# A graph attention layer whose first norm is transposed by DMAs and VectorE instead of TensorE

**Profiler page.** How to read it: one execution, slowest core, us unless ns; L and a number is a source line. 1 busy time by engine, 2 the same in 40 slices (tenths; PEclk the granted TensorE clock), 3 DMA queues, 4 the chain that set the end, 5 groups by cost and what they waited for, 6 DMA issues and landing times.

```text
span 724.2 us, 22087 instructions
## 1 busy us (share of the span) xinstructions
PE 712.9 (98%) x7500; PEld 696.7 (96%) x7500; DVE 605.5 (84%) x2161; ACT 487.8 (67%) x1575; POOL 283.5 (39%) x328
## 2 busy tenths in 40 slices
PE   8899999999999999999999999999999999999998
PEld 8789999999999999999999999999999999999997
DVE  4899888888787988878888787988878888877874
ACT  3587767676577775667676577775667676667731
POOL 1353543324443234443324443234443324443310
PEclk8999999999999999999999999999999999999999
DMA  9101111001111011111001111011111101110000
GB/s 288 41 23 38 53 52 53 30 22 50 51 51 51 24 45 33 51 51 51 27 24 51 51 51 51 23 44 34 51 51 51 24 27 52 37 38 31 17 16 30
DMA packets 37539, 33.23 MB, mean 46 GB/s; under 512 B 2304, under 2 KB 37120, under 8 KB 37504
## 3 DMA queue, kind: packets, MB, share of 16 engines
q1 hardware_dynamic: 36416, 31.74, 14.4%
q10 hardware_dynamic: 1088, 1.05, 0.4%
HBM read 24.39 MB, written 8.39 MB: 45 GB/s over the span
## 4 chain that ended last, share of the span: by engine, by line
PE 94%; DVE 2%; DMA 1%; SPq 1%; issue 1%; POOL 0%; ACT 0%; DVEq 0%; POOLq 0%; ACTq 0%
PE step L163 30%; PE mlp L168 25%; PE att L366 7%; PE mix L168 6%; PE mix L163 6%; PE att L168 6%; PE att L357 5%; PE mix L377 4%; PE step L393 3%; PE step L331 2%; DMA x_in<-in_x_dram 1%; SPq L194 1%; DVE sneg L798 1%; POOL prob L269 0%; DVE probT L809 0%
## 5 line engine op out<-in xcount | busy, mean ns | idle before, releaser
L269 POOL TENSOR_TENSOR prob<-prob,rinv 128x512 f32<-128x512 f32 x128 | 130.4, 1041 | 371.7 <-DVE rinv L805 371.6
L651 ACT ACTIVATE prob<-sneg,mneg 128x128 f32<-128x128 f32 x512 | 198.3, 390 | 5.1 <-DVE mneg L798 3.5
L168 PE MATMUL mlp<-w_lo,h_hi 128*128 128x256 f32 x512 | 145.8, 285 | 0.0
L168 PE MATMUL mlp<-w_hi,h_lo 128*128 128x256 f32 x512 | 142.9, 279 | 0.0
L168 PE MATMUL mlp<-w_hi,h_hi 128*128 128x256 f32 x512 | 142.9, 279 | 0.0
L643 ACT ACTIVATE h<-step,bias_col 128x256 f32<-128x256 f32 x192 | 78.8, 472 | 80.4 <-DVE h_lo L747 45.2
L798 DVE CUSTOM_DVE_ANT_0 sneg<-att,edge_bias 128x128 f32<-128x128 f32 x512 | 114.5, 284 | 0.3 <-issue 0.2
L163 PE MATMUL step<-n2T_hi,w_lo 128*128 128x256 f32 x384 | 110.2, 287 | 0.0
L747 DVE TENSOR_TENSOR h_lo<-h,h_hi 128x512 fp32r<-128x512 f32 x128 | 99.5, 777 | 12.8
L163 PE MATMUL step<-n2T_hi,w_hi 128*128 128x256 f32 x384 | 107.4, 280 | 0.0
L163 PE MATMUL step<-n2T_lo,w_hi 128*128 128x256 f32 x384 | 107.1, 279 | 0.0
(11 more groups left out here) (115 smaller groups left out, 1888.4 us busy)
## 6 DMA issues: line engine op xcount, KB each, us to landing
x_in<-in_x_dram SPq DMA_DIRECT2D x32, 256.0 KB, 2.7
x_res<-in_x_dram SPq DMA_DIRECT2D x32, 256.0 KB, 2.7
out_dram<-y SPq DMA_DIRECT2D x32, 256.0 KB, 2.2
adj_in<-in_adj_dram SPq DMA_DIRECT2D x32, 128.0 KB, 2.5
w_raw<-in_L_gnn_w_dram SPq DMA_DIRECT2D x2, 1024.0 KB, 12.2
wq_raw<-in_L_gnn_wq_dram ACTq DMA_DIRECT2D x1, 256.0 KB, 3.9
wk_raw<-in_L_gnn_wk_dram ACTq DMA_DIRECT2D x1, 256.0 KB, 4.2
wv_raw<-in_L_gnn_wv_dram ACTq DMA_DIRECT2D x1, 256.0 KB, 5.4
```

The lines of the kernel that those rows point to most:

```text
L168: mm = nc.tensor.matmul(psum, l, r[:, k, :], start=first and t == 0, stop=last and t == 2, skip_group_check=skip)
L269: pool.tensor_tensor(prob[:, j, heads, :], prob[:, j, heads, :], rinv[:, j, heads].unsqueeze(2).to_broadcast([P, 4, P]), ALU.mult).then_in ...
L651: e = act.activation(prob[:, j, hh, :], sneg[:, j, hh, :], ACT.Exp, bias=mneg[:, j, hh:hh + 1], scale=-1.0, accum_out=lsum[:, j, hh:hh + 1])
```

**Starting point.**

- time, median of 3 runs: 724.63 us (724.52 to 725.0)
- the profiled execution, its own time: 725.99 us
- its span: 724.2 us
- PE busy: 712.9 us (98%)
- DVE busy: 605.5 us (84%)
- ACT busy: 487.8 us (67%)
- POOL busy: 283.5 us (39%)
- granted clock of TensorE, mean: 0.992
- chain that ended last: PE 94%, DVE 2%, DMA 1%
- DMA queue of SyncE: 36416 packets, 31.74 MB, 14.4% of 16 engines' span

**Reference program.**

```python
def reference(x, adj, ...):                      # x (64,128,256), adj (64,128,128) int32
    nx = _ln(x, ln1_g, ln1_b)
    q = (nx @ wq + bq).reshape(b, s, H, HD).transpose(0, 2, 1, 3)
    k = (nx @ wk + bk).reshape(b, s, H, HD).transpose(0, 2, 1, 3)
    v = (nx @ wv + bv).reshape(b, s, H, HD).transpose(0, 2, 1, 3)
    bias = jnp.where(adj > 0, 0.1 * adj * adj, -jnp.inf)[:, None]
    scores = jnp.einsum('bhqd,bhkd->bhqk', q, k) / np.sqrt(HD) + bias
    attn = jax.nn.softmax(scores, axis=-1)
    out = jnp.einsum('bhqk,bhkd->bhqd', attn, v).transpose(0, 2, 1, 3).reshape(b, s, d)
    x1 = x + (out @ wo + bo)
    n2 = _ln(x1, ln2_g, ln2_b)
    return x1 + jax.nn.gelu(n2 @ w1 + b1, approximate=False) @ w2 + b2
```

**Change tried.** From pair 5 on, GpSimd computes `nx` in two instructions (subtract the mean, multiply by rstd). SyncE then issues 16 DMAs per pair, from SBUF to SBUF, each of which moves a 32x32 block of each of four 128x128 pieces to its transposed place in `nx_z`. VectorE turns every 32x32 block in itself with one instruction (`nx_blocks`), into `nxT`. ScalarE and VectorE read `nxT` in SBUF where they read a PSUM bank. The order in which SyncE loads `x_in` changes with it, and `ln1_stats` waits for GpSimd's apply.

```diff
+        nx_z = sb("nx_z", [P, GG, DC, P])
...
+        nxT = sb("nxT", [P, DC, T])
@@ sync
+            def move_blocks(g):
+                sp.wait_ge(p_nx, g - 4 * UNIT)
+                sp.sem_inc(sp_alone, 1)
+                for a in range(4):
+                    for b in range(4):
+                        sp.dma_start(nx_z[32 * b:32 * b + 32, :, :, 32 * a:32 * a + 32].rearrange("p j k t -> p (j k) t"),
+                                     nx[32 * a:32 * a + 32, :, :].rearrange("p j (k d) -> p (j k) d", k=DC)[:, :, 32 * b:32 * b + 32]
+                                     ).then_inc(dma_z, 16)
             def slot(g, par, has):
+                if has(2):
+                    move_blocks(g + 2 * UNIT)
+                if has(4) and has(2):
+                    load_x(g + 4 * UNIT, par)
+                rest(g, par, has)
+            def early(g, par, has):
                 if has(4) and has(2):
                     sp.wait_ge(d_nx, g + 3 * UNIT)
                     sp.sem_inc(sp_alone, 1)
                     load_x(g + 4 * UNIT, par)
+                rest(g, par, has)
+            def rest(g, par, has):
...
-            for s in range(-2, FIRST):
-                slot(UNIT * s, s % 2, lambda k: s + k >= 0)
+            for s in range(-2, FIRST - 1):
+                early(UNIT * s, s % 2, lambda k: s + k >= 0)
+            slot(UNIT * (FIRST - 1), (FIRST - 1) % 2, lambda k: True)
@@ gpsimd
+            def ln1_apply(g, par):
+                pool.wait_ge(p_rs1, g + UNIT)
+                wait(pool, d_nxF, g - 5 * UNIT)
+                pool.tensor_tensor(nx[:, :, :], x_in[par][:, :, :], mv1[:, :, 0:1].to_broadcast([P, GG, D]),
+                                   ALU.subtract).then_inc(p_xm, UNIT)
+                pool.wait_ge(p_xm, g - 4 * UNIT)
+                pool.tensor_tensor(nx[:, :, :], nx[:, :, :], rs1[:, :].unsqueeze(2).to_broadcast([P, GG, D]),
+                                   ALU.mult).then_inc(p_nx, UNIT)
             def slot(g, par, has):
                 before = g - UNIT
+                if has(2):
+                    ln1_apply(g + 2 * UNIT, par)
                 if has(0):
                     scale_prob(g, 0)
...
                 rstd1(5 * UNIT)
+                pool.wait_ge(s_nxT, 5 * UNIT)
+                ln1_apply(5 * UNIT, 1)
@@ tensor, slot (and pair 5 in the prologue)
-                if has(2):
-                    if has(-2):
-                        pe.wait_ge(a_h, two_ago + 4)
-                    elif has(1):
-                        pe.wait_ge(a_qk, ahead + HALF)
-                    nx_transpose(g + 2 * UNIT)
@@ scalar
+            def nxF_high(g):
+                act.wait_ge(d_nxF, g - 4 * UNIT)
+                act.wait_ge(s_v, g)
+                act.copy(nxT_hi[:, :, :], nxT[:, :, :]).then_inc(a_nxT, UNIT)
...
-                    nxT_high(g + 2 * UNIT)
+                    nxF_high(g + 2 * UNIT)
@@ vector
             def ln1_stats(g, par):
                 dve.wait_ge(dma_x[par], g + 16 - UNIT * par)
+                if not isinstance(g, int) or g > 5 * UNIT:
+                    dve.wait_ge(p_nx, g - 5 * UNIT)
...
+            def nx_blocks(g):
+                dve.wait_ge(dma_z, (g - 4 * UNIT) * 32)
+                dve.transpose(nxT[:, :, :].rearrange("p k (j t) -> p j k t", j=GG), nx_z[:, :, :, :]).then_inc(d_nxF, UNIT)
+            def nxF_low(g):
+                dve.wait_ge(a_nxT, g + UNIT)
+                low(nxT_lo[:, :, :], nxT[:, :, :], nxT_hi[:, :, :]).then_inc(d_nxT, UNIT)
...
                 if has(1):
-                    nxT_low(ahead)
+                    nxF_low(ahead)
...
                 if has(2):
-                    ln1_apply(g + 2 * UNIT, par)
+                    nx_blocks(g + 2 * UNIT)
```

More of the change, by code:

```diff
@@ L137, in gnn_layer @@
         d_st1, d_mv1, p_ve1, p_rs1, d_nx = sem("d_st1"), sem("d_mv1"), sem("p_ve1"), sem("p_rs1"), sem("d_nx")
+        dma_z, p_xm, p_nx, d_nxF = sem("dma_z"), sem("p_xm"), sem("p_nx"), sem("d_nxF")
         s_nxT, a_nxT, d_nxT = sem("s_nxT"), sem("a_nxT"), sem("d_nxT")
@@ L591, in prologue @@
                 pe.wait_ge(a_h, 12)
-                nx_transpose(5 * UNIT)
                 prob_transpose(3 * UNIT, 1, 1)
@@ L737, in prologue @@
                 gelu(1 * UNIT, 1, step[:, 1, :])
-                nxT_high(5 * UNIT)
+                nxF_high(5 * UNIT)
                 gelu(1 * UNIT, 2, mix)
@@ L1032, in prologue @@
                 edges(4 * UNIT)
-                ln1_apply(5 * UNIT, 1)
+                nx_blocks(5 * UNIT)
                 residual(2 * UNIT, 0)
```

**After the run.** Slower: a run takes 20.3% more time than it did.

The changed kernel takes 871.86 us (870.7 to 873.48), against 724.82 us of the kernel before beside it: a ratio of 1.203, interval 1.2019 to 1.2049. It is 147 us slower; the forecast was 756 us, some 32 us slower, with 795 at the top of its range.

The account below looks back on a forecast made before the run. TensorE bounds the kernel before; after, a loop of 4.3 + 7.2 + 2.4 + (5.7 to 7.4) + 2.4 = 22.0 to 23.7 us does. At 23.0, 1.25 us more for about 26 pairs adds 32 us: 756 us, range 720 to 795.

Parts of the forecast that it names:

- this loop: Once per pair, block turn through VectorE, GpSimd and SyncE's DMAs to the next turn: 22.0 to 23.7 us, longer than a pair.
- the spacing of the issues: SyncE's 16 DMAs per pair: 0.37 us per issue alone, 0.49 us apart back to back; last starts 5.7 to 7.4 us after first.
- The sum: Length of the loop per pair: 4.3 + 7.2 + 2.4 + (5.7 to 7.4) + 2.4 = 22.0 to 23.7 us.
- GpSimd's terms: GpSimd in the loop: 7.2 us from scaling the probabilities to its next rstd, then 2.4 for the new subtract and multiply.
- The landing: End of the DMA chain: the last of SyncE's 16 DMAs lands some 2.4 us after its start; the next turn waits.
- VectorE's term: VectorE from the block turn's place to the end of the second reciprocal: 4.3 us without idle time.
- the gain: TensorE loses four transposes, some 0.43 us, in 27 of 32 pairs: 11.6 us, giving 713 us if everything new stayed hidden.
- The forecast's other side: Small DMAs issue faster than 0.37 us, loop under 21.3 us, TensorE still bounds: 713 to 716 us; chance of faster 0.21.

**Why the prediction was right in direction and wrong in size.**

**The main cause.** The change puts a loop into the pipeline: VectorE's block turn, the value copy and the second reciprocal behind it, GpSimd's scaling of the probabilities, its adds and rstd, its new apply of the norm, 16 DMA issues of SyncE, the landing, and the next pair's block turn. In the trace after it takes 27.25 us, where a pair took 21.74, and VectorE idles 178.8 us before the 27 turns. With the turn reading blocks that had landed a pair earlier (so with the norm of the pair before), and all other work kept, the kernel took 729.14 us instead of 871.86; with the turn merely moved later in VectorE's slot it took 733.76. So 138 to 143 of the 147 us are the loop; the forecast had 32 us for it.

**Right: the mechanism.** The forecast named this loop, its members and their order, and that it would outlast TensorE's work for a pair. That stands.

**Wrong: the spacing of the issues.** The sum gave 5.7 to 7.4 us from the first to the last of the 16 issues, by issues of 0.37 us alone (15 of these make 5.6) and a spacing of 0.49 us at the start of the kernel. It is 9.75 us: each of these issues takes 0.60 and the next starts 0.65 us after it. Against the middle of its range this term alone lacks 3.2 of the 4.4 us by which the middle of the whole sum, 22.85, fell short of 27.25. It was taken from other DMAs, nearly all of them loads of 128 and 256 KB, 8 and 16 times the bytes of these, as if a smaller DMA could not take longer to issue. Why these take longer was not tested. With only 8 of the 16 issued the kernel took 733.11 us.

**Wrong: GpSimd's terms.** From the scaling to the end of its rstd it took 7.92 us, where 7.2 was put, and its two new instructions 3.02 where 2.4 was put. Together these two lack 1.3 us. The rstd's power took 1.29 us against 0.70 before, and the subtract has a median of 1.58 and a minimum of 1.04. The forecast mentioned slowing only for VectorE, without a price. In the trace after, VectorE's low part of `h` and apply of the second norm ran beside the power; in the trace before it was VectorE's copy of the transposed probabilities out of PSUM. That this difference stretches GpSimd is read from the overlap and was not tested.

**Wrong: nothing for the handovers.** Four of them, 0.10 to 0.22 us each, make 0.6 us. The landing gives some back: 1.8 us where 2.4 was put. VectorE's term, 4.3, was 4.17.

**Why small errors became a large one.** The time lost is loop minus pair, and then times 26. The forecast took a loop of 23.0 us against a pair of 21.74 and had 1.25 us, the difference of two long numbers; a loop 18% longer than forecast makes the loss 4.4 times as large. The range of 22.0 to 23.7 us for the loop left no room for that, and even 795 us, the top of the forecast, stands for a loop of only 24.4 us. A further consequence is seen, not a cause: TensorE waits 101.7 us for the residual, and its granted clock averages 0.66 in the five microseconds after one such wait, while the loop contains no work of it. In the kernel whose turn reads the blocks of a pair earlier TensorE has no such wait, and its clock is 1.0 over the whole span.

**Half right: the gain.** 11.6 us were put for the transposes, on the condition that all else stays hidden. TensorE's busy time fell by 11.0 us in the kernel that leaves them out with nothing in their place, but its time only by 7.8, to 716.8 us, since TensorE then waits 3.4 us for VectorE's copies of the probabilities. The forecast's other side, 713 to 716 us if the DMAs were fast enough, was thus just missed even with nothing in the transposes' place.

**The smaller cost.** Even with the loop cut, at 729.14 us, the kernel stayed 12.3 us above the 716.8 us without any transposition. With GpSimd's apply also cut to 2 of 256 columns this went to 0.3 us (717.1), and VectorE's apply of the second norm from a mean of 741 to 408 ns; the longest one with GpSimd's work in full took 1.26 us. So GpSimd's new work beside VectorE costs about 12 us, and the small packets nothing that is measured. The Trainium skill, in "SBUF — State Buffer", section "Who interferes with whom", says that GpSimd shares a pair of ports with VectorE, which a VectorE instruction needs for a second SBUF input or in a mode that takes both ports, and that DMAs have ports of their own. The times agree with it on both counts, 741 against 408 ns and 432 DMAs at no measured cost; which port an instruction used is not seen in the traces.

**Read but not tested.** Moving the turn later left 733.76 us, 4.6 more than reading a pair back. The move concerned only the steady slots: in the prologue VectorE still idles 4.6 us before its first turn, and right behind it TensorE waits 4.0 us for the value copy. The kernel that reads a pair back has no such wait (its longest for that copy is 0.7 us). That fits the difference, but no run took this wait away alone.

**What to carry to other kernels.**

When work moves from a busy engine to a chain of idle ones, add up the loop from the chain's last product back to its first input through each engine's fixed order; it must be shorter than one period of the pipeline, and what it is longer by is paid in every period. A consumer placed late in the slot takes the same chain off the path, here 138 us for one moved line; so does one that reads what was issued a period earlier (143 us), if the work that uses it is moved a period on. The Trainium skill, in "DMA: Bandwidth & Descriptors", section "Rules for kernel authors", advises to issue a DMA early and to wait on its semaphore late. The two runs here agree, with 138 and 143 us.

**What the runs showed of the hardware.**

An issue from SyncE of an SBUF-to-SBUF DMA of 16 KB in 128-byte pieces took 0.60 us (0.585 at the least), longer than the 0.37 us of a load of 256 KB, and they start 0.65 us apart (16 took 10.35 and 10.28 us in two kernels, eight took 5.13 us). Its landing took 1.8 us, shorter than the 2.7 us of the large loads. The block turn of 128x512 float32 on VectorE took 0.71 us. GpSimd's 128x2 power took 1.29 us beside two instructions of VectorE that read SBUF, against 0.70 us in the kernel before beside a copy out of PSUM: even an instruction with two columns can take nearly twice as long. VectorE's apply of a norm, 128x256 float32, had a median of 0.41 us and took up to 1.26 us beside GpSimd's 128x512 instructions.
